# Other places for the small steps of a turn among the convolutions of an audio tower

## The diff under test

Only the table `EXTRA` is different; every operation, tile and semaphore is the same. Among the moves: a2 goes from the end of unit 8 to its middle, ahead of the first-layer group that follows there, and the three pieces of batch 1's root stand together; a7 and x6 go from unit 3 to units 5 and 4; c9 and c10 go behind b in unit 6; x0 goes to the half of unit 7; y goes behind `even` in unit 2, and n-1 into unit 1. Where two places touch (the end of unit 2 and the start of unit 3), the list that results is the same.

```diff
 EXTRA = {0: {"early": "a4", "late": "c-2 c-1"},
-         1: {"even": "c0 c1", "mid": "n-0"},
-         2: {"first": "z n-1 a5", "early": "n-2", "half": "c2 y", "last": "c3 s c4 a6"},
-         3: {"late": "x6", "last": "a7"},
-         4: {"last": "c5"},
-         5: {"first": "c6", "early": "c7 n00 n01", "late": "a8"},
-         6: {"half": "c8 c9 n02", "even": "a0 b w"},
-         7: {"late": "c10", "last": "x0 c11 c12"},
-         8: {"half": "a1", "mid": "c13 n10 n11", "late": "n12", "last": "a2"},
-         9: {"late": "a3 c14", "last": "c15"},
+         1: {"mid": "n-0 c0 c1", "late": "n-1"},
+         2: {"early": "z", "half": "n-2", "even": "y c2 a5", "last": "c3"},
+         3: {"first": "s c4 a6", "last": "c5"},
+         4: {"last": "x6"},
+         5: {"early": "c6 c7 n00", "half": "n01 a7", "late": "a8"},
+         6: {"early": "n02", "even": "c8 a0 b c9 w c10"},
+         7: {"half": "x0", "last": "c11 c12"},
+         8: {"half": "a1", "mid": "n10 n11 n12 c13 a2"},
+         9: {"late": "a3 c14 c15"},
          10: {}}
```

## The program it belongs to

```python
h = x[:, None, :]
for w, g, b, s in zip(conv_ws, ln_gs, ln_bs, strides):   # kernels 10,3,3,3,3,2,2; strides 5,2,2,2,2,2,2
    h = _conv1d(h, w, s)
    h = jnp.swapaxes(h, -2, -1)
    h = _fp32_layernorm(h, g, b)
    h = jnp.swapaxes(h, -2, -1)
    h = jax.nn.gelu(h, approximate=False)
h = _fp32_layernorm(jnp.swapaxes(h, 1, 2), fln_g, fln_b) @ proj_w + proj_b
h = h + attention(_layernorm(h))     # 12 heads, no softmax
h = h + ffn(_layernorm(h))           # four common and four unique experts, routed
```

## Where the time went without the edit

| | |
|---|---|
| time, median of 3 runs | 2695.48 us (2694.16 to 2697.85) |
| the profiled execution's own time | 2697.31 us |
| its span | 2695.5 us |
| PE (TensorE matmul) busy | 2350.1 us, 87% |
| DVE (VectorE) busy | 1760.4 us, 65% |
| ACT (ScalarE) busy | 1393.0 us, 52% |
| 1000 to 1600 us: PE, DVE, ACT busy | 576.53, 440.80, 372.81 us |
| 1000 to 1600 us: granted clock | 0.99 |
| chain that ended last | PE 68%, DVE 17%, issue 6% |

### Its profile

One profiled execution on the slowest core, in us unless ns is written; L12 is line 12 of the kernel. 1 busy time (PEld: TensorE's weight loads), 2 busy tenths in 40 slices (PEclk: granted clock), 3 DMA queues, 4 the chain that ended last, 5 costly groups with the idle time before them and its releaser, 6 DMA issues.

```text
span 2695.5 us, 54720 instructions
## 1 busy us (share of the span) xinstructions
PE 2350.1 (87%) x16042; PEld 1352.8 (50%) x16043; DVE 1760.4 (65%) x4398; ACT 1393.0 (52%) x2437; POOL 180.0 (7%) x215
## 2 busy tenths in 40 slices
PE   3999999999999999999999999999998642999960
PEld 1444444444444444444444444444444432999960
DVE  2777777777777777777777777777776454653341
ACT  1556666666666666666656666666664210323310
POOL 2000000000000000000000000000000004042221
PEclk9999999999999999999999999999999755999985
DMA  4000000000000000000000000000000015122212
GB/s 145 6 6 5 5 5 5 6 8 5 5 5 5 5 5 5 5 5 5 5 5 7 7 5 5 5 5 5 5 0 1 1 47 158 38 77 67 65 50 65
DMA packets 59589, 57.92 MB, mean 21 GB/s; under 512 B 12536, under 2 KB 55384, under 8 KB 59424
## 3 DMA queue, kind: packets, MB, share of 16 engines
q1 hardware_dynamic: 53408, 44.86, 5.9%
q0 software_dynamic: 6144, 12.59, 1.6%
HBM read 35.88 MB, written 21.53 MB: 21 GB/s over the span
## 4 chain that ended last, share of the span: by engine, by line
PE 68%; DVE 17%; issue 6%; POOL 2%; ACT 2%; DVEq 1%; SPq 1%; DMA 0%; POOLq 0%; ACTq 0%
PE ps_y L1347 21%; PE ps_c L1347 12%; PE ps_v L1413 5%; PE ps_r L1424 5%; PE ps_c L1336 4%; DVE pool L984 3%; PE ps_r L1571 2%; PE ps_w L1300 2%; PE ps_c L1571 2%; PE ps_y L1561 2%; PE ps_w L1561 2%; PE ps_y L1562 2%; PE ps_w L1562 2%; DVE pool L963 2%; PE ps_w L1319 1%
## 5 line engine op out<-in xcount | busy, mean ns | idle before, releaser
L1347 PE MATMUL ps_y<-pool 128*128 128x500 f32 x1816 | 912.6, 605 | 7.8 <-DVE pool L963 5.7
L750 ACT ACTIVATE pool<-pool,aff_sb 128x500 f32<-128x500 f32 (+2 forms) x557 | 428.2, 769 | 222.4 <-DVE pool L984 221.3
L740 ACT ACTIVATE pool<-pool 128x500 f32<-128x500 f32 (+2 forms) x592 | 337.9, 571 | 379.5 <-DVE pool L971 258.5
L971 DVE TENSOR_TENSOR pool<-ps_y,pool 128x500 f32<-128x500 f32 x454 | 307.7, 678 | 222.3 <-PE ps_y L1347 131.6
L984 DVE TENSOR_TENSOR pool<-pool,ps_r 128x500 f32<-128x500 f32 (+2 forms) x592 | 359.4, 607 | 119.6 <-PE ps_r L1424 82.4
L1347 PE MATMUL ps_c<-pool 128*128 128x500 f32 (+2 forms) x1004 | 417.4, 521 | 17.3 <-ACT pool L734 15.0
L1347 PEld LDWEIGHTS ps_y<-pool 128*128 128x128 f32 x1816 | 299.6, 190 | 218.0 <-issue 170.8
L963 DVE TENSOR_TENSOR pool<-pool 128x500 f32<-128x500 f32 x454 | 286.4, 672 | 16.5 <-ACT pool L718 12.8
L1424 PEld LDWEIGHTS ps_r<-parts,select_sb 128*128 128x128 bf16 x2368 | 147.3, 98 | 294.6 <-issue 224.3
L1424 PE MATMUL ps_r<-parts,select_sb 128*128 128x125 bf16 (+2 forms) x2368 | 220.0, 214 | 35.3 <-DVE pool L984 24.7
L1347 PEld LDWEIGHTS ps_c<-pool 128*128 128x128 f32 x1004 | 171.5, 195 | 147.7 <-issue 82.5
(11 more groups left out here) (229 smaller groups left out, 3143.9 us busy)
## 6 DMA issues: line engine op xcount, KB each, us to landing
pool<-in_xt SPq DMA_DIRECT2D x480, 19.5 KB
xs_dram<-h SPq DMA_DIRECT2D x31, 192.0 KB, 2.9
pool<-xs_dram SPq DMA_DIRECT2D x62, 96.0 KB, 1.9
pool<-in_w SPq DMA_DIRECT2D x8, 576.0 KB
yc_dram<-pool SPq DMA_DIRECT2D x34, 96.0 KB
pool<-in_w SPq DMA_DIRECT2D x8, 384.0 KB
out_dram<-h SPq DMA_DIRECT2D x16, 186.0 KB
yu_dram<-pool SPq DMA_DIRECT2D x28, 96.0 KB
```

The costliest lines, as they stand in the source:

```text
L740: nc.scalar.activation(sq[:, k % 2, 0:n], ycp[:, k % YCOPIES, 0:n], ACT.Square).then_inc(sq_done, 1)
L750: nc.scalar.activation(dst, src, ACT.Identity if layer == 7 else ACT.Gelu, bias=aff_sb[:, 1, layer:layer + 1], scale=aff_sb[:, 0, layer:la ...
L971: nc.vector.tensor_tensor(ycp[:, k % YCOPIES, :], ps_y[:, 0 if first else 1, 0:N], shared, ALU.add).then_inc(added, 1)
L1347: return mm(wide(bank), w, rows, start=start, stop=stop)
```

## Forecast, written ahead of the run

The prediction took TensorE to bound the loop, with only waits able to change. Its terms, -0.2 and +0.15 us, gave -0.05 us a turn, times 31 turns about -2 us: 2693 us, range 2670 to 2714.

## On the chip

The edit hardly moved the run time (-0.27%).

The kernel takes 2688.39 us (median; 2680.84 to 2691.15) where the one before takes 2695.75 us, both over 17 runs side by side. The ratio is 0.9973, 95% interval 0.9966 to 0.9981: 0.27% or 7.4 us less. The profiled execution's span is 2687.3 us, 8.2 us less than before.

What follows compares the result with a forecast made beforehand.

Steps and rivals of the forecast that it cites:

- The wait of a2 for ScalarE at the end of unit 8: End of unit 8: a2's 1.35 us wait goes, but TensorE then waits about 1.7 us at unit 9's bcast.
- The pieces of batch 1's root together: VectorE, unit 8: keeping the root's pieces together saves a hand-over, perhaps 0.2 us a turn.
- The sum c9, now behind b in unit 6: Unit 6: c9's 0.35 to 0.42 us of matmuls, which filled TensorE ahead of b, now follow it: about +0.3 us.
- With a7 out of the way: Unit 6: c7 lands some 0.4 us sooner, a7's VectorE copy (0.26 us) joins the chain; b moves -0.1 to -0.15 us.
- The way to a slower kernel: Units 5 and 6: a7's copy without the earlier start, plus all of c9; some 0.4 us a turn, 2707 us.
- The sum: Whole turn: -0.2 us (root's pieces) + 0.15 us (unit 6) = -0.05 us, times 31 turns about -2 us.
- its likeliest value: Whole kernel: forecast time of 2693 us, about 2 us less than before.
- nearly equal chances: Whole kernel: faster by over 0.2% 0.36, within 0.2% 0.34, slower by over 0.2% 0.30.
- A turn of about 61.5 us: Loop: TensorE is busy 576.53 of 600 us, so only some 2.4 us a turn can be gained.

## Review

### Why the prediction was right on the side and short on the size

The main cause of the measured 0.27% lies in units 3 to 5, where a column sum was put into a hole that TensorE could not avoid. The two single units there use the one bank `ps_c`, and the second has to wait until ScalarE has copied the first one's result out: it starts 1.25 or 1.26 us after the first one's last matmul starts, in all four orders that were traced here. The sum of slot 5 (c5), which used to run behind the second single, runs in that hole now, so that the sum of slot 7 (c7) ends earlier. VectorE's root needs c7, and TensorE waits for VectorE at the bcast that follows (0.13 us with the sums alone, 0.19 to 0.23 in the other three). With the moves of units 3 to 5 alone the root started 0.51 us sooner, an undisturbed turn (one in which TensorE's clock does not fall) went from 62.44 to 62.12 us, and the kernel took 2682.08 us where the one before took 2696.1. With the sums c5, c6 and c7 alone moved it was 61.99 us a turn, and 2680.28 us against 2694.22. Of the other parts, the root of batch 1 in one piece saves 0.17 us a turn, and the moves of units 6 and 7 cost 0.23.

Point by point:

- *The wait of a2 for ScalarE at the end of unit 8, 1.35 us a turn, goes, and all of it comes back at the next bcast.* Right. With a2 alone moved the undisturbed turn stayed at 62.44 us, and TensorE waited 1.86 us at the bcast of unit 9. VectorE's add, normalise, root, add and normalise stand between `even` and that bcast, almost without a gap, and a2 is not among them.
- *The pieces of batch 1's root together save a hand-over, 0.2 us.* Right: with all of unit 8's moves alone the turn fell by 0.17 us, and the 0.22 us for which VectorE stood still between two of the pieces are gone.
- *The sum c9, now behind b in unit 6, costs 0.3 us.* Right but for the size: the moves of units 6 and 7 alone cost 0.23 us a turn, because b waits for VectorE at the same time as ever and the sum that filled TensorE ahead of b now follows it.
- *With a7 out of the way c7 lands 0.4 us sooner; less a7's copy on VectorE, that makes 0.1 to 0.15 us.* This is the step that failed, in its reason and its size. a7's leaving brings nothing by itself: with a7 and x6 alone moved the hole stayed open, TensorE's wait in it grew from 0.33 to 0.58 us, the root started when it did before, the copy came into VectorE's chain, and the turn rose by 0.19 us. It is c5 in the hole that brings c7 forward, and no term of the sum stood for that: with the sums alone the root starts 0.44 us sooner, with a7 gone as well 0.51. Less the 0.19 us that the copy costs, the moves of these units are worth 0.32 us, not 0.1 to 0.15.
- *The way to a slower kernel: a7's copy without an earlier start, and c9, together 0.4 us a turn.* Both costs were there, 0.19 and 0.23 us when tried alone; c5 in the hole and the root in one piece outweighed them.
- *The sum.* Predicted -0.05 us a turn; measured -0.24. The parts tried alone give -0.32 - 0.17 + 0.23 = -0.26 us, so about +0.02 is left for the moves in units 1 and 2, which were not tried alone, and for what the parts do to each other. 0.24 us in some 30 turns is 7.2 us, and 7.4 were measured. That agreement is closer than single executions show: in the two that were profiled the turns behind the first are 6.8 us shorter in all, the first turn is 2.5 us shorter, mostly by the clock, and the rest 1.1 us longer. The time of 2688.39 us lies within the range given, 2670 to 2714, 4.6 us below its likeliest value, but so do all the kernels tried here (2680 to 2701 us), so that this says little for the mechanism. That the kernel came out faster was in part luck: the sum was a small difference of terms, the larger gain was not in it, and faster, unchanged and slower had been given nearly equal chances. The likeliest value stood for a change within 0.2%, and the measured one is just over it.
- *A turn of about 61.5 us, of which 2.4 can be gained.* The turn is 62.44 us, or 1.2 us more in some; the waits sum to 2.4 us as said.

### What to carry to other kernels

A wait that disappears from the list is a gain only if the next thing behind it can start earlier; here a wait of 1.35 us a turn vanished in one place and came back a few steps later, and the turn did not change by a hundredth of a microsecond. Look for a hole that must stay (a single bank waiting for its copy) and ask which work that stands *behind* it could run *in* it; moving other work out of the hole only leaves it empty. When several moves are made at once, price each alone: this change holds one part worth 0.45 us a turn and two that take back about 0.2 us each, and the sums alone gave a faster kernel (0.9945 of the time before) than the whole change (0.9973).

### What the runs showed of the hardware that was not expected

Some turns are 1.2 us longer than the others, in every kernel, and the clock of TensorE makes them so. Two turns of the kernel before show it, from the bcast of unit 9 on; the first is a long one, the second an undisturbed one:

```profile
240.42 0.39 PE L1424 MATMUL ps_r<-parts,select_sb 128*128 128x125 bf16 x4 [0.24 <-DVE pool L984]
240.65 1.68 PE L1347 MATMUL ps_c<-pool 128*128 128x248 f32 x4
242.12 1.48 PE L1444 MATMUL ps_a<-pool 128*128 128x384 f32 x2
...
304.06 0.39 PE L1424 MATMUL ps_r<-parts,select_sb 128*128 128x125 bf16 x4 [0.24 <-DVE pool L984]
304.29 1.10 PE L1347 MATMUL ps_c<-pool 128*128 128x248 f32 x4
305.23 0.81 PE L1444 MATMUL ps_a<-pool 128*128 128x384 f32 x2
```

The stretches of the same kernel around them (window, us, busy us of each engine, then TensorE's granted clock, DMA share, GB/s):

```profile
240.00:245.50 5.50, 5.26 (x35) 3.14 (x34) 1.77 (x5) 3.71 (x8) 0.00 (x0) 0.69 0.00 0
...
302.00:308.00 6.00, 4.95 (x42) 3.41 (x42) 3.86 (x12) 4.79 (x10) 0.00 (x0) 1.00 0.00 0
```

After the 1.35 and 0.24 us in which TensorE stood still, the clock stayed at its upper level of 2.4 GHz in the undisturbed turn (granted 1.00) and fell to the lower, 1.2 GHz, for a part of the long one (0.69 over the stretch); a3's row (L1444) takes 1.48 us there instead of 0.81. In each kernel the slow matmuls of a3 occur in just the long turns. The Trainium skill (TensorE: Matmul & The Clock Gate, section "HAM oscillation — how this bites in real kernels") tells of a kernel in which long waits for a DMA between groups of matmuls drop the array to half clock, so that the next group starts slow. The long turns show such a drop behind waits for other engines; but in 19 of the 27 turns of the kernel before the same waits of 1.35 and 0.24 us left the clock at 1.00, so the waits alone do not decide it.

How many turns are hit differs: 8 and 7 of 27 before and after, and 2 to 11 in the other kernels, each in one profiled execution. At 1.2 us each this is as large as the effects sought, and it is why the undisturbed turn, not the time alone, tells the parts apart. The long turns are not scattered at random: with the sums alone every fourth turn of the 27 is long, with unit 8's moves alone every eleventh, after the change mostly every third. What sets this spacing was not tried and stays open.

The first turn differs too. From the first b to the second it is 55.3 us before and 52.8 after. The rows of both kernels have the same lengths up to 62 us; then the same two matmuls of 500 columns take 2.00 us before (at 63.10 us) and 1.08 after (at 63.19 us), and the matmuls that start at 69.24 us before start at 67.46 after, which makes 1.9 us of the difference. After the change the granted clock is 0.50 from 40 to 62 us and 0.98 from 62 to 67. That the clock rose later before is read from these lengths alone: the view gives 1.00 there, which does not fit them.
